# Second stage of a two-stage kernel: turning rows and gated rows through VectorE blocks and scratch memory instead of TensorE

**Profile.** One profiled execution on the slowest core, in us unless ns is written; L12 is line 12 of the kernel. 1 busy time (PEld: TensorE's weight loads), 2 busy tenths in 40 slices (PEclk: granted clock), 3 DMA queues, 4 the chain that ended last, 5 costly groups with the idle time before them and its releaser, 6 DMA issues.

```text
span 1971.8 us, 29062 instructions
## 1 busy us (share of the span) xinstructions
PE 1879.4 (95%) x10332; PEld 1618.7 (82%) x10332; DVE 1426.9 (72%) x2019; ACT 1046.0 (53%) x1303; POOL 985.3 (50%) x488
## 2 busy tenths in 40 slices
PE   5999999999999999999998469999999999999999
PEld 4788888878787878787877469999999999999998
DVE  5988888888888888888886465555555555555553
ACT  3787888888787878787877351112211122222211
POOL 3767676767676767676766123333333333333330
PEclk8999999999999999999999779999999999999999
DMA  3111111121111111111111331111111111111110
GB/s 118 55 65 65 64 59 68 58 70 55 68 58 68 60 64 64 61 67 57 71 43 49 132 114 65 65 64 64 64 60 57 57 58 59 60 64 64 64 43 33
DMA packets 44003, 127.69 MB, mean 65 GB/s; under 512 B 4224, under 2 KB 14080, under 8 KB 43968
## 3 DMA queue, kind: packets, MB, share of 16 engines
q1 hardware_dynamic: 39360, 110.44, 15.9%
q0 software_dynamic: 4608, 16.78, 2.8%
HBM read 93.65 MB, written 33.55 MB: 65 GB/s over the span
## 4 chain that ended last, share of the span: by engine, by line
PE 81%; DVE 8%; issue 6%; ACT 3%; POOL 1%; DMA 1%; SPq 0%; POOLq 0%; ACTq 0%; DVEq 0%
PE ps L52 23%; PE ps L54 22%; PE ps L53 22%; PE ps L680 6%; PE ps L1175 3%; PE ps L670 3%; DVE k_min L508 2%; DVE ql L479 2%; DVE m_lo L539 1%; ACT ek L347 1%; DVE q_sum L499 1%; ACT m_hi L370 1%; PE ps L688 1%; PE ps L1190 1%; DMA g_col<-in_L_xattn_g 0%
## 5 line engine op out<-in xcount | busy, mean ns | idle before, releaser
L278 POOL TENSOR_TENSOR eq<-eq,q_inv 128x1024 f32<-128x1024 f32 x128 | 242.4, 1904 | 142.2 <-DVE q_inv L504 142.2
L282 POOL TENSOR_TENSOR kT_lo<-kT,kT_hi 128x1024 fp32r<-128x1024 f32 x128 | 304.4, 2401 | 0.6 <-ACT kT_hi L329 0.5
L970 POOL TENSOR_TENSOR rstd<-veps,minus_half 128x1 f32<-128x1 f32 x32 | 17.5, 546 | 558.8 <-DVE veps L1142 558.8
L52 PE MATMUL ps<-w_ra_hi,xT_hi 128*128 128x384 f32 (+1 forms) x768 | 258.6, 337 | 0.0
L53 PE MATMUL ps<-w_ra_lo,xT_hi 128*128 128x384 f32 (+1 forms) x768 | 253.0, 329 | 0.0
L54 PE MATMUL ps<-w_ra_hi,xT_lo 128*128 128x384 f32 (+1 forms) x768 | 253.0, 329 | 0.0
L995 ACT CAST hT_hi<-ps 128x512 fp32r<-128x512 f32 x64 | 37.7, 589 | 338.8 <-PE ps L1175 338.8
L347 ACT ACTIVATE ek<-ps,k_min 128x1024 f32<-128x1024 f32 x128 | 142.4, 1113 | 120.7 <-DVE k_min L508 120.7
L52 PE MATMUL ps<-w_b_hi,hT_hi 128*128 128x512 f32 x512 | 204.9, 400 | 0.0
L53 PE MATMUL ps<-w_b_lo,hT_hi 128*128 128x512 f32 x512 | 202.3, 395 | 0.0
L54 PE MATMUL ps<-w_b_hi,hT_lo 128*128 128x512 f32 x512 | 202.1, 395 | 0.0
(11 more groups left out here) (146 smaller groups left out, 4739.8 us busy)
## 6 DMA issues: line engine op xcount, KB each, us to landing
x_sb<-in_x SPq DMA_DIRECT2D x64, 512.0 KB, 4.8
ctx_hi<-in_ctx POOLq DMA_DIRECT2D x32, 512.0 KB, 3.7
ctx_sb<-in_ctx SPq DMA_DIRECT2D x32, 512.0 KB, 3.3
attention_out<-o_sb SPq DMA_DIRECT2D x32, 512.0 KB, 2.6
o_sb<-attention_out SPq DMA_DIRECT2D x32, 512.0 KB, 4.0
out<-out_sb SPq DMA_DIRECT2D x32, 512.0 KB, 4.7
x<-in_L_ffn_A SPq DMA_DIRECT2D x2, 512.0 KB, 4.4
hg<-in_L_ffn_A SPq DMA_DIRECT2D x2, 512.0 KB, 4.9
```

Source lines behind the costliest of these rows:

```text
L52: pe.matmul(out, stat_hi, mov_hi, start=first, stop=False)
L278: pool.tensor_tensor(v, v, per_row(q_inv[:, i, :], 2 * HEADS, DH), ALU.mult).then_inc(q_normed, 1)
L282: pool.tensor_tensor(kT_lo[:, i % 2, :, :], kT[:, i % 2, :, :], kT_hi[:, i % 2, :, :].bitcast(F32), ALU.subtract).then_inc(kT_lo_ready, 1)
```

**Starting point.**

- time, median of 3 runs: 1973.03 us (1971.98 to 1973.74)
- profiled execution: time, span: 1973.83 us, 1971.8 us
- mean granted TensorE clock: 0.986 of full speed
- busy over the span: TensorE, VectorE, ScalarE, GpSimd: 95%, 72%, 53%, 50%
- chain that ended last: TensorE 81%, VectorE 8%, issue 6%, ScalarE 3%
- part of that chain in line 1175 (all turns by TensorE in the second stage): 3%

**Computes.**

```python
def _L0_ffn_ref(x, A, B, Wr):            # K, TOPK, RANK = 64, 16, 16
    scores = xf @ Wr.T
    top_vals, top_idx = jax.lax.top_k(scores, TOPK)
    gates = jax.nn.softmax(top_vals, axis=-1)
    G = jnp.zeros((N, K), xf.dtype).at[jnp.arange(N)[:, None], top_idx].set(gates)
    h = jnp.einsum('nd,krd->nkr', xf, A)
    out = jnp.einsum('nkr,kdr->nd', h * G[:, :, None], B)
    return (out * SCALING).reshape(*prefix, -1)
x = x + _L0_xattn_ref(_layernorm(x, axis=-1), ctx_4096, Wq, Wkv, Wout, b_out, g)
x = x + _L0_ffn_ref(_layernorm(x, axis=-1), A, B, Wr)
```

**Change tried.** The 16 turns per batch leave TensorE. VectorE turns 32x32 blocks into a new tile, the sync engine's queue stores it to a scratch tensor in memory and, when it has landed, fetches it back in four transfers that put the blocks in place. ScalarE then copies the high part and GpSimd, not VectorE, subtracts the low part, both from SBUF. The steps are arranged anew: `result` of a batch runs one step after its `hidden`, the attention rows are prepared three steps ahead, the residual rows `x2` have three buffers instead of two, and there is one more step at either end. The weight jobs at the start use three raw buffers instead of four and are loaded from ScalarE's queue. The core of the diff:

```diff
+EARLY_JOBS = A_JOBS + 4
...
+    x_turn_dram = nc.dram_tensor("x_turn", (P, N), F32).ap()
+    h_turn_dram = nc.dram_tensor("h_turn", (P, KR), F32).ap()
...
-        SQ = XT = ps[:, 0]
+        SQ = ps[:, 0].rearrange("p a b -> p (a b)")
         VAR = ps[:, 0, 0, 0:NBLK]
-        HT = ps[:, 1, 0]
         H = [ps[:, 2, 0], ps[:, 2, 1], ps[:, 1, 1]]
         R = ps[:, 3]
         flat = "p a b -> p (a b)"
+        Q = P // BLK
+
+        def blocks_by_group(buf):
+
+            return buf.rearrange("p (q m i) -> p m q i", q=Q, m=NCH)
+
+        def blocks_in_order(buf):
+
+            return buf.rearrange("p (m q i) -> p m q i", q=Q, m=NCH)
+
+        def turned_blocks(buf):
+
+            return buf.rearrange("p (c m i) -> p m c i", c=Q, m=NCH)
+
+        def turned(buf):
+
+            return buf.rearrange("p m (c i) -> p m c i", c=Q)
 
...
+            def fetch_turned(dst, dram, done):
+                src = dram.rearrange("(c j) (q e) -> q j c e", c=Q, q=Q)
+                for q in range(Q):
+                    sp.dma_start(dst[q * BLK:(q + 1) * BLK, :].rearrange("j (c e) -> j c e", c=Q),
+                                 src[q]).then_inc(done, 16)
+
+            def turn_x(b):
+                sp.wait_ge(x_blocked, b + 1)
+                sp.dma_start(x_turn_dram, x_blk[:, :]).then_inc(x_stored, 16)
+                sp.wait_ge(x_stored, 16 * b + 16)
+                fetch_turned(work, x_turn_dram, x_back)
+
+            def turn_h(t):
+                if not isinstance(t, int) or t > 0:
+                    sp.wait_ge(h_lo_ready, t)
+                    sp.sem_inc(h_raw_free, 1)
+                sp.wait_ge(h_blocked, t + 1)
+                sp.dma_start(h_turn_dram, h_blk[:, :]).then_inc(h_stored, 16)
+                sp.wait_ge(h_stored, 16 * t + 16)
+                fetch_turned(h_raw, h_turn_dram, h_back)
+
...
+            def step(t, par, tri):
+                if on(t, -2):
+                    sp.wait_ge(added, t - 1)
+                    sp.dma_start(out[t - 2], out_sb[:, :]).then_inc(stored, 16)
...
+                if on(t, 1):
+                    turn_x(t + 1)
+                if on(t, 0):
+                    turn_h(t)
...
-                    pool.wait_ge(var_ready, u + 1)
+                if on(t, -1):
+                    pool.wait_ge(h_hi_ready, t)
+                    pool.tensor_tensor(turned(hT_lo), turned_blocks(h_raw[:, :]), turned(hT_hi).bitcast(F32),
+                                       ALU.subtract).then_inc(h_lo_ready, 1)
+                if on(t, 2):
+                    pool.wait_ge(rstd_c_ready, v + 1)
+                    y = o_blk[:, :].rearrange("p (n c) -> p n c", c=BLK)
+                    pool.tensor_tensor(y, y, per_row(rstd_c[:, :], NBLK, BLK), ALU.mult).then_inc(y_blocked, 1)
+                if on(t, 1):
+                    pool.wait_ge(x_hi_ready, b + 1)
+                    pool.tensor_tensor(turned(xT_lo), turned_blocks(work[:, :]), turned(xT_hi).bitcast(F32),
+                                       ALU.subtract).then_inc(x_lo_ready, 1)
+                if on(t, 3):
+                    pool.wait_ge(var_ready, v + 2)
+                    wait_for(pool, y_blocked, v + 1)
                     pool.tensor_tensor(rstd_c[:, :], var_c[:, :], w["minus_half"][:, 0:1].broadcast_to([P, NBLK]),
                                        ALU.pow).then_inc(rstd_c_ready, 1)
-                    pool.wait_ge(rstd_c_ready, u + 1)
-                    v = o_blk[:, :].rearrange("p (n c) -> p n c", c=BLK)
-                    pool.tensor_tensor(v, v, per_row(rstd_c[:, :], NBLK, BLK), ALU.mult).then_inc(y_blocked, 1)
...
-            def turned_hidden(t, half):
-                act.wait_ge(h_turned, 2 * t + half + 1)
-                wait_for(act, r_made, t)
-                dst = hT_hi[:, half * 4:half * 4 + 4, :].rearrange(flat)
-                act.copy(dst, HT).then_inc(h_hi_ready, 1)
...
+                if on(t, -1):
+                    act.wait_ge(h_back, 64 * t)
+                    wait_for(act, r_made, t - 1)
+                    act.copy(turned(hT_hi), turned_blocks(h_raw[:, :])).then_inc(h_hi_ready, 1)
...
+                if on(t, 1):
+                    act.wait_ge(x_back, 64 * b + 64)
                     wait_for(act, h_made, 3 * b)
-                    act.copy(xT_hi[:, :, :].rearrange(flat), XT.rearrange(flat)).then_inc(x_hi_ready, 1)
...
+            def turn_hidden(t):
+                dve.wait_ge(h_gated, 3 * t + 3)
+                wait_for(dve, h_stored, 16 * t)
+                if isinstance(t, int) and t == 0:
+                    dve.wait_ge(w_lo_ready, WEIGHT_JOBS)
+                dve.transpose(blocks_by_group(h_blk[:, :]), blocks_in_order(hg[:, :])).then_inc(h_blocked, 1)
+
+            def turn_x(b):
+                dve.wait_ge(xn_ready, b + 1)
+                wait_for(dve, x_stored, 16 * b)
+                dve.transpose(blocks_by_group(x_blk[:, :]), blocks_in_order(work[:, :])).then_inc(x_blocked, 1)
 
...
+                if on(t, -2):
+                    add_out(t - 2, (tri + 1) % 3)
+                if on(t, 1):
+                    residual(b, p, (tri + 1) % 3)
+                if on(t, 0):
+                    top_scores(t)
+                if on(t, 1):
+                    shift_x(b)
+                if on(t, 0):
+                    gates(t)
+                    gate_hidden(t, 0)
+                if on(t, 1):
+                    turn_x(b)
...
+                if on(t, 0):
+                    gate_hidden(t, 1)
+                    gate_hidden(t, 2)
...
+                if on(t, 0):
+                    turn_hidden(t)
+                if on(t, 2):
+                    dve.wait_ge(y_blocked, v + 1)
+                    dve.transpose(o_sb[:, par, :], o_blk[:, :]).then_inc(y_ready, 1)
...
-            def turn(dst, src, done):
-                for n in range(src.shape[1] // P):
-                    last = pe.transpose(dst[:, n * P:(n + 1) * P], src[:, n * P:(n + 1) * P], ident[:, :])
-                last.then_inc(done, 1)
-
...
-            def step(t, par, mix, ahead, rest_, early):
-                b, u = t + 1, t + 2
-                if mix:
+            def step(t, par, tri):
+                u = t + 3
+                if on(t, 0):
                     if isinstance(t, int) and t == 0:
-                        pe.wait_ge(w_lo_ready, A_JOBS)
+                        pe.wait_ge(w_lo_ready, EARLY_JOBS)
                     pe.wait_ge(x_lo_ready, t + 1)
-                    weights(t, "start")
-                    wait_for(pe, h_gated, 3 * (t - 1) + 1)
-                    hidden(0, range(NCH)).then_inc(h_made, 1)
-                weights(t, "scores")
-                if isinstance(t, int) and t == 0:
-                    pe.wait_ge(w_lo_ready, WEIGHT_JOBS - 1)
+                    wait_for(pe, h_gated, 3 * t)
+                    for g in range(len(GROUPS)):
+                        hidden(g)
+                weights(t, "x")
+                weights(t, "h")
+                if on(t, -1):
+                    pe.wait_ge(h_lo_ready, t)
+                    wait_for(pe, added, t - 1)
+                    if isinstance(t, int) and t == 1:
+                        pe.wait_ge(w_lo_ready, WEIGHT_JOBS)
+                    result(range(KCH - 2))
                 weights(t, "o")
-                if rest_:
-                    pe.wait_ge(h_lo_ready, 2 * t)
-                    result(range(KCH // 2, KCH)).then_inc(r_made, 1)
-                if early:
-                    if isinstance(t, int) and t == -2:
+                if on(t, 3):
+                    if isinstance(t, int) and t == FIRST_MIX:
                         pe.wait_ge(row_mean_ready, 1)
                     pe.wait_ge(sq_summed, u + 1)
                     pe.matmul(VAR, row_mean[:, :], sq_part[:, :], start=True, stop=True).then_inc(var_made, 1)
-                weights(t, "y")
-                weights(t, "norm")
-                if mix:
-                    wait_for(pe, h_gated, 3 * (t - 1) + 2)
-                    hidden(1, range(NCH)).then_inc(h_made, 1)
-                    wait_for(pe, h_gated, 3 * (t - 1) + 3)
-                    hidden(2, range(NCH // 2))
-                    pe.wait_ge(h_gated, 3 * t + 2)
-                    wait_for(pe, h_lo_ready, 2 * t)
-                    turn(HT, hg[:, 0:BANK], h_turned)
-                    hidden(2, range(NCH // 2, NCH)).then_inc(h_made, 1)
-                    pe.wait_ge(h_lo_ready, 2 * t + 1)
-                    wait_for(pe, added, t)
-                    if isinstance(t, int) and t == 0:
-                        pe.wait_ge(w_lo_ready, WEIGHT_JOBS)
-                    result(range(1))
-                if ahead:
-                    pe.wait_ge(xn_ready, b + 1)
-                    wait_for(pe, var_ready, min(b + 2, BATCHES) if isinstance(b, int) else b + 2)
-                    turn(XT.rearrange(flat), work[:, :], x_turned)
-                weights(t, "x")
-                if mix:
-                    pe.wait_ge(h_gated, 3 * t + 3)
```

(195 more changed lines are left out.)

90 lines of the change are left out of this document (19 added, 71 removed).

**After the run.** Run time went down by 1.5%.

The changed kernel takes 1942.76 us (median of 4 runs, 1942.03 to 1943.42) against 1973.03 us: a ratio of 0.9847, with a 95% interval of 0.983 to 0.9864, so it is 30 us or 1.5% faster.

The account below looks back on a forecast made before the run. The prediction took TensorE to bound the steady second stage, its floor falling from 25.1 to 23.3 us per batch. From 1973 us it took 54 for the turns and added 8 for the ends: 1927 us, range 1910 to 1985.

Parts of the forecast that it names:

- The cause of the gain: Steady second stage: TensorE sets the pace; 16 turns fewer save about 1.75 us per batch, some 54 us over 31 steps.
- The loop through memory: Normalized rows, from the end of a `result` to the next `hidden`: some 21.5 us, fitting the 23.3 us floor by about 2.
- The rival that the trip would stretch a loop beyond the step: Normalized rows' loop: fetch pieces, queueing and in-order waits add 5 us, making 26.5 per batch and 2024 us; chance slower 0.15.
- the 8 us taken off for the two ends: Pipeline ends: one partly idle step at the start and the last batch's wait for memory cost 8 us together.

**Why the time came out at 1943 us and not at 1927.**

The 16 turns per batch were 1.74 us of TensorE's step, and taking them off gained 55 us over the 32 batches; a second stage whose first batch ends 24 us later took back 43% of it.

**The cause of the gain: right, in mechanism and in size.** The prediction held that TensorE sets the pace of the second stage, and that taking 16 turns off it saves 1.75 us per batch, 54 us in all. The step went from 25.10 to 23.36 us, 1.74 less, and from the first finished batch to the last the kernel gained 55.2 us. It is shown by the experiment that put 16 idle turns per batch back on TensorE and left the rest of the change in place: the step returned to 25.1 us and the time rose to 2001 us. With the turns' time back nothing of the steady gain was left, so the new order and GpSimd's subtraction give none by themselves.

**The loop through memory: it fits, but the tightest loop was not summed.** The prediction summed 21.5 us for the normalized rows, from the end of one `result` (the output product) to the next `hidden` (scores and hidden rows), and gave it 2 us of room. The trace has 22.0 us and 1.4 us of room, with the store at 2.6 us as foreseen and the fetch at 4.5 instead of 4.0. It left out GpSimd's own loop, in which a power of 5.4 us for a later batch stands between one batch's low part and the next batch's normalization: 22.7 of 23.4 us. That this loop fitted was luck, since nothing was reckoned for it. The rival that the trip would stretch a loop beyond the step did not come true, but it was near: with one more store in the trip, 2.6 us, the step was 25.7 us and the kernel took 2011 us.

**The term that was mis-sized: the 8 us taken off for the two ends.** The prediction priced "one partly idle step at the start" and a wait at the end together at 8 us, without a row of the start behind it. The first batch ends 23.7 us later than before (1218.2 instead of 1194.5 us); the end costs little by comparison, one wait of 3.6 us for the last hidden rows. So 55 us of gain less 24 us of start make the 31 us between the spans, where 54 less 8 made the 46 forecast.

Two mistakes are in the term. In the steady step the trip through memory is hidden, but at the start nothing hides it: with fills in place of the weights in both kernels, the changed one has 7.5 us more between the normalization of batch 0 and its hidden rows. And the step put in at the start isn't partly idle but nearly all latency: `result` of batch 0 comes a step after its `hidden`, so TensorE takes batch 1's hidden rows first and waits for them, and the first batch's turned hidden rows come back late themselves. In the same pair it is 50.0 us instead of 32.3 from the first hidden rows to the end of batch 0.

**The weight jobs are not needed for the loss, but have a part in it as it stands.** The change also gave the loading and turning of A, B and Wr three raw buffers for four and other places, and TensorE waited 25 us for these jobs at the start instead of 13. Still, with the jobs taken out of both kernels, the first batch of the changed one ends 32.0 us later than that of the other, more than the 23.7 us with jobs. So the longer fill alone makes a loss of this size. In the changed kernel as it is, fill and jobs run into each other: batch 1's rows were back from memory by about 1174 us, but ScalarE, which goes through the last weight jobs and the squares of batch 3 first, copied their high part at 1189.0. With that copy ahead of the squares, and the variance of batch 3 made later, batch 1 started 6.2 us earlier and the span was only 1.6 us shorter, since batch 2's rows came no earlier. How the 23.7 us divide between the trip, the moved `result` and the jobs is not shown: the traces were only read for it, and neither the trip nor the moved `result` was undone alone. The lower granted clock at the start cost some 2 us in either kernel, so it explains little.

**What to carry to other kernels.**

Where one engine is full, taking work off it pays by the distance between starts that the work took (here 1.74 us of the 1.75 forecast), as long as the longest loop past the other engines fits in the new, shorter step. Add that loop up, and also the loop that each engine's program order closes: here the unsummed one was the tighter. A pipeline made deeper to hide a new latency shows that latency once, at the start (7.5 us here), and a stage moved back by a step can add most of a step to the time of the first result (17.7 us here, with a step of 23.4). So price the start as a chain of waits of its own, from the rows of the start, and not as a share of the steady step. With 32 steps a start 24 us longer took back 43% of 55 us.

**What the runs showed of the hardware.**

Small VectorE instructions were held by GpSimd. `shift`, one column of 128 rows, took 0.19 us in the kernel before and 1.48 us in the step shown (medians of 32: 0.19 and 1.49), ending as GpSimd's subtraction ends (1506.11 and 1506.10), and the scaling of the gates took 1.34 us instead of 0.25 beside the next GpSimd product:

```profile
1503.70 2.40 POOL L1024 TENSOR_TENSOR hT_lo<-h_raw,hT_hi 128x1024 fp32r<-128x1024 f32 x1
...
1504.63 1.48 DVE L1186 SCALAR_TENSOR_TENSOR shift<-mv,rstd 128x1 f32<-128x1 f32 x1
...
1506.05 1.98 POOL L1029 TENSOR_TENSOR o_blk<-o_blk,rstd_c 128x1024 f32<-128x1024 f32 x1
...
1506.74 1.34 DVE L1158 TENSOR_SCALAR gate<-gate_raw,gate_inv 128x64 f32<-128x64 f32 x1
```

`shift` lies in the loop of the normalized rows, so 1.3 us of its 22.0 are this. Not every GpSimd instruction holds VectorE: in the kernel before, `shift` ran for 0.19 us at 1500.94 beside GpSimd's power of 5.43 us that had begun at 1500.88, and in the changed kernel a VectorE instruction with two full inputs took its usual 1.28 us in the midst of a power:

```profile
1216.70 5.42 POOL L1037 TENSOR_TENSOR rstd_c<-var_c,minus_half 128x32 f32<-128x32 f32 x1
...
1219.56 1.28 DVE L1174 SCALAR_TENSOR_TENSOR x<-o_sb,g_col,x_sb 128x1024 f32<-128x1024 f32 x1
```

The Trainium skill, "SBUF — State Buffer", section "SBUF: two separate sides", says that a VectorE instruction with two inputs in SBUF and a GpSimd instruction that reads SBUF share one pair of ports as a lock, which the first of them keeps for its whole instruction. The trace agrees for `shift` beside the subtraction (1.48 us instead of 0.19) and differs for the power, which also reads SBUF (1.28 us within its 5.42); there the measurement decides.
